# A flag from the low parts of the FFN weights: a running maximum by PSUM bank, and the branch on it five blocks earlier

**Profiler page.** How to read it: one execution, slowest core, us unless ns; L and a number is a source line. 1 busy time by engine, 2 the same in 40 slices (tenths; PEclk the granted TensorE clock), 3 DMA queues, 4 the chain that set the end, 5 groups by cost and what they waited for, 6 DMA issues and landing times.

```text
span 1768.7 us, 31589 instructions
## 1 busy us (share of the span) xinstructions
PE 1669.5 (94%) x9496; PEld 1086.3 (61%) x9496; DVE 1257.9 (71%) x2422; ACT 1118.2 (63%) x2122; POOL 1397.8 (79%) x903
## 2 busy tenths in 40 slices
PE   5787999999999999999999999999999999999986
PEld 4343666666666666666666666666666666666654
DVE  5655777777777777777777777777777777777643
ACT  1444667666666766666676666667666666766643
POOL 0365888888898888888988888898888889888883
PEclk9898999999999999999999999999999999999998
DMA  5555455445545544554554455455445544544200
GB/s 121 97 98 101 85 112 119 85 95 115 110 98 109 121 84 97 118 107 95 108 121 87 95 116 108 99 103 121 89 96 113 109 103 98 122 91 97 62 24 24
DMA packets 117115, 174.79 MB, mean 99 GB/s; under 512 B 18240, under 2 KB 54720, under 8 KB 116928
## 3 DMA queue, kind: packets, MB, share of 16 engines
q1 hardware_dynamic: 116928, 172.62, 47.5%
HBM read 53.02 MB, written 16.78 MB: 39 GB/s over the span
## 4 chain that ended last, share of the span: by engine, by line
PE 56%; issue 16%; POOL 11%; ACT 8%; DVE 6%; DMA 1%; SPq 0%; POOLq 0%; DVEq 0%; ACTq 0%
PE ps_f L698 10%; PE ps_st L623 9%; PE ps_f L712 9%; PE ps_pv L638 8%; PE ps_s L602 8%; POOL x L429 4%; POOL tile_sum L417 4%; PE ps_m L649 4%; ACT probs L819 3%; POOL hid_lo L447 3%; PE ps_m L680 2%; DVE row_neg L1003 2%; ACT x L838 1%; PE ps_m L669 1%; DVE hid L1060 1%
## 5 line engine op out<-in xcount | busy, mean ns | idle before, releaser
L1003 DVE TENSOR_REDUCE row_neg<-ps_s 128x1 f32<-128x512 f32 x1024 | 694.2, 683 | 299.0 <-PE ps_s L602 291.8
L819 ACT ACTIVATE probs<-ps_st 128x512 f32<-128x512 f32 x1024 | 602.1, 600 | 299.3 <-PE ps_st L623 252.6
L417 POOL TENSOR_TENSOR tile_sum<-tile_sum,probs 128x1024 f32<-128x1024 f32 x256 | 608.6, 2396 | 6.6 <-ACT probs L819 6.6
L623 PE MATMUL ps_st<-g_stack,k_stack 100*128 100x512 f32 x1024 | 451.5, 442 | 4.2 <-issue 3.5
L602 PE MATMUL ps_s<-k_stack,g_stack 98*128 98x512 f32 x1024 | 413.6, 405 | 29.5 <-DMA g_stack<-c_rows 11.9
L698 PE MATMUL ps_f<-x_t,gu_hi 128*128 128x512 f32 x1536 | 424.0, 399 | 5.4 <-DVE tanh_g L1050 3.2
L413 POOL TENSOR_TENSOR tile_sum<-probs 128x1024 f32<-128x1024 f32 x128 | 304.0, 2395 | 88.6 <-ACT probs L819 87.8
L698 PEld LDWEIGHTS ps_f<-x_t,gu_hi 128*128 128x128 f32 x1536 | 287.2, 189 | 80.8 <-DVE tanh_g L1050 6.2
L623 PEld LDWEIGHTS ps_st<-g_stack,k_stack 100*128 100x128 f32 x1024 | 194.7, 190 | 193.3 <-issue 137.7
L638 PE MATMUL ps_pv<-probs,x_v 128*32 128x512 f32 x2048 | 276.6, 613 | 0.0
L447 POOL TENSOR_TENSOR hid_lo<-hid,hid_hi 128x512 fp32r<-128x512 f32 x192 | 246.4, 1292 | 22.6 <-ACT hid_hi L860 22.6
(11 more groups left out here) (113 smaller groups left out, 1610.8 us busy)
## 6 DMA issues: line engine op xcount, KB each, us to landing
k_stack<-xt SPq DMA_DIRECT2D x256, 128.0 KB, 2.5
g_stack<-gt_hi SPq DMA_DIRECT2D x128, 256.0 KB
x_a<-in_L_attn_x SPq DMA_DIRECT2D x32, 512.0 KB, 7.7
k_stack<-xt SPq DMA_DIRECT2D x256, 64.0 KB, 2.1
g_stack<-gt_lo SPq DMA_DIRECT2D x64, 256.0 KB
x_v<-in_L_attn_x SPq DMA_DIRECT2D x64, 256.0 KB, 6.1
x_r<-in_L_attn_x SPq DMA_DIRECT2D x32, 512.0 KB, 7.0
out_x<-x SPq DMA_DIRECT2D x32, 512.0 KB, 2.6
```

What stands on the lines that cost most here:

```text
L417: nc.gpsimd.tensor_tensor(total, total, probs[:, here % RING, heads, :], ALU.add).then_inc(add_done, 1)
L623: mm(ps_st[:, j % 2, :], k_stack[0:ROWS, slot, k * P:(k + 1) * P], g_stack[0:ROWS, slot, :], start=True, stop=True).then_inc(st_ready, 1)
L819: nc.scalar.activation(probs[:, here % RING, j, :], ps_st[:, j % 2, :], ACT.Exp).then_inc(exp_done, 1)
L1003: v.tensor_reduce(row_neg[:, g, j, q:q + 1], ps_s[:, q % 2, :], AX.X, ALU.max, negate=True).then_inc(max_done, 1)
```

**Timings so far.**

- time, median of 3 runs: 1771.89 us (1771.05 to 1776.8)
- time of the profiled execution: 1770.49 us
- its span: 1768.7 us
- TensorE matmul busy (PE): 1669.5 us, 94%
- VectorE busy (DVE): 1257.9 us, 71%
- ScalarE busy (ACT): 1118.2 us, 63%
- GpSimd busy (POOL): 1397.8 us, 79%
- granted TensorE clock, whole span: 0.985
- granted clock, 140 to 150, 150 to 160, 160 to 170, 170 to 180 us: 0.79, 0.89, 0.60, 1.00

**Computes.**

```python
def lowrank(xh, U, V, b):
    return einsum('bshr,hdr->bshd', einsum('bshd,hrd->bshr', xh, V), U) + b
q, k, v = lowrank(xh, Uq, Vq, bq), lowrank(xh, Uk, Vk, bk), lowrank(xh, Uv, Vv, bv)
attn = softmax(einsum('bqhd,bkhd->bhqk', q, k) / DH ** 0.5)
x = layernorm(x + einsum('bhqk,bkhd->bqhd', attn, v).reshape(32, 512, 256))
gate = einsum('bsd,hd->bsh', x, w_gate / 127)      # integers from -127 to 127
up   = einsum('bsd,hd->bsh', x, w_up / 127)
x = layernorm(x + einsum('bsh,dh->bsd', silu(gate) * up, w_down / 127))
```

**Patch.** After each bank of low weights VectorE takes that bank's largest absolute value (128x512 to one column). At the end of block 17 it takes the maximum of the nine columns. TensorE's sum over the partitions becomes one matmul instead of two and moves into block 18; so does VectorE's copy of the sum. TensorE branches after block 18 instead of after block 23.

```diff
-        lo_max = sb("lo_max", [P, 2])
+        lo_part = sb("lo_part", [P, 3 * KD * HT * P // BANK])
+        lo_max = sb("lo_max", [P, 1])
...
+        FLAG_BLOCK = 2 * PREP_BANKS
...
             def sum_low_weights():
                 pe.wait_ge(lo_max_done, 1)
-                mm(ps_f[0:1, 0, 0:1], lo_max[:, 0:1], sum_into[:, 0:1], start=True, stop=False)
-                mm(ps_f[0:1, 0, 0:1], lo_max[:, 1:2], sum_into[:, 0:1], start=False, stop=True).then_inc(flag_mm, 1)
+                mm(ps_f[0:1, 0, 0:1], lo_max[:], sum_into[:, 0:1], start=True, stop=True).then_inc(flag_mm, 1)
...
-            def blocks(s, general):
-                for i in range(BLOCKS):
+            def blocks(s, general, part=range(BLOCKS)):
+                for i in part:
...
+                    if number == FLAG_BLOCK:
+                        sum_low_weights()
                     values(s, i)
...
-                    if s.trip is None and number == 2 * PREP_BANKS + 4:
-                        sum_low_weights()
...
-            blocks(Step(2), False)
+            step, upto = divmod(FLAG_BLOCK + 1, BLOCKS)
+            assert step == 2
+            blocks(Step(step), False, range(upto))
             pe.wait_ge(flag_done, 1)
             any_lo = pe.value_load(flag[0:1, 0:1].bitcast(I32))
 
             def rest(general):
-                for s in range(3, NB + 5):
+                blocks(Step(step), general, range(upto, BLOCKS))
+                for s in range(step + 1, NB + 5):
                     blocks(Step(s), general)
...
                 v.tensor_tensor(lo, ps_f[:, bank % 2, :], hi.bitcast(F32), ALU.subtract).then_inc(prep_t_lo, 1)
+                dve.wait_ge(prep_t_lo, bank + 1)
+                v.tensor_reduce(lo_part[:, bank:bank + 1], lo.bitcast(F32), AX.X, ALU.max,
+                                apply_absolute_value=True).then_inc(lo_part_done, 1)
 
             def largest_low_weights():
-                dve.wait_ge(prep_t_lo, PREP_BANKS)
-                v.tensor_reduce(lo_max[:, 0:1], gu_lo[:].rearrange("p w k n -> p (w k n)").bitcast(F32), AX.X, ALU.max,
-                                apply_absolute_value=True)
-                v.tensor_reduce(lo_max[:, 1:2], wd_lo[:].rearrange("p k n -> p (k n)").bitcast(F32), AX.X, ALU.max,
-                                apply_absolute_value=True).then_inc(lo_max_done, 1)
+                dve.wait_ge(lo_part_done, PREP_BANKS)
+                v.tensor_reduce(lo_max[:], lo_part[:], AX.X, ALU.max).then_inc(lo_max_done, 1)
...
+                    if s.trip is None and s.c * BLOCKS + i == FLAG_BLOCK:
+                        dve.wait_ge(flag_mm, 1)
+                        v.tensor_copy(flag[:], ps_f[0:1, 0, 0:1]).then_inc(flag_done, 1)
                     maxima(s, i, 3)
...
                         low_weights(number // 2)
-                    if s.trip is None and number == 2 * PREP_BANKS + 2:
-                        largest_low_weights()
-                    if s.trip is None and number == 2 * PREP_BANKS + 5:
-                        dve.wait_ge(flag_mm, 1)
-                        v.tensor_copy(flag[:], ps_f[0:1, 0, 0:1]).then_inc(flag_done, 1)
+                        if number == 2 * PREP_BANKS - 1:
+                            largest_low_weights()
```

More of the change, by code:

```diff
@@ L216, in build @@
         prep_t_lo = sem("prep_t_lo")
+        lo_part_done = sem("lo_part_done")
         lo_max_done = sem("lo_max_done")
```

**Outcome.** New time over old: 0.9960, so close to no change.

| | before | after |
|---|---|---|
| median | 1771.85 us (6 runs) | 1765.49 us (6 runs, 1763.76 to 1769.01) |
| ratio | | 0.9960, 95% interval 0.9946 to 0.9975 |
| profiled execution, span | 1768.7 us | 1762.0 us |
| mean granted clock of the profiled execution | 0.985 | 0.993 |

In a second comparison the changed kernel took 1766.43 us (11 runs) against 1771.13 us (16 runs): ratio 0.9976, interval 0.9965 to 0.9988. So the change makes the kernel faster: the medians differ by 6.4 and 4.7 us of 1771 us, and the two intervals together reach from 2.1 to 9.6 us.

A forecast was written before the change was run, and what follows sets the result against it. In the first 170 us no engine is full and the chain passes between engines; then TensorE is nearly always busy. Removed 6.7 us, added 3.7 us, so -3.0 us, and 1 us more from the clock: 1768.0 us, range 1763.0 to 1772.0.

The forecast's parts named there:

- The likeliest outcome named: Whole kernel: a time inside the 0.3% that counts as no change, chance 0.69, against faster 0.26 and slower 0.05.
- The stall of 5.08 us gives only 3.2 us: TensorE's idle time behind VectorE's two long reductions goes, but the next scores wait for copies of g: 3.2 us gained.
- Reductions in blocks 9, 13 and 17 hide, those of blocks 11 and 15 cost 0.75 us each: Blocks 9 to 17: a DMA wait takes up three reductions; two lie ahead of the next transpose of x, 1.5 us lost.
- The branch costs the same 3.5 us in block 18, and the wait of 2.33 us hides part of it: 2.2 us lost, with the reduction of block 17: Block 18: branch 3.5 us plus reductions of block 17 about 1 us, about half hidden by the wait: 2.2 us lost.
- The clock gives 1 us: Behind the old branch, 160 to 170 us, clock 0.60 of full: fewer idle stretches mean less low clock, 1 us gained.
- The other way that was named: Copies of block 20, late by the branch, bind block 23; low clock moves earlier: 1773 us; chance of slower 0.05.
- A shift in block 25 reaches the end: After the first 170 us TensorE is nearly always busy, so a shift at 170 us reaches the end.

**Why the prediction was right in its range, and where some of its sizes were wrong.**

The forecast was 1768.0 us, 1763 to 1772 us, by a sum of -3 us of work and -1 us of clock. The measured medians, 1765.5 and 1766.4 us, lie in the range and on the forecast side. The likeliest outcome named was less than 0.3% of change: the two comparisons gave 0.40% less, which is outside it, and 0.24% less, which is inside.

The main cause: the branch on the flag became cheaper, because the short reductions had the flag ready by block 18 without a stall ahead of it. In block 23 the branch cost 6.3 us: from the projection of that block to `make_g` of block 25 the kernel before took 13.6 us, and 7.3 us with the branch left out. In block 18 it costs 4.4 and 4.9 us up to the transposes of x in block 20, and 3.7 and 4.1 us by block 25 (two traces of the changed kernel, against one of the same kernel without the branch). By the medians of those kernels it cost 8.0 us before and costs 2.1 to 3.0 us now.

Where no branch stands, the short reductions bring little. The stretch from block 20 to 23, freed of the two long ones, became 2.7 and 3.1 us shorter, but the nine short ones take 1.9 and 2.8 us of that back ahead of block 16. With the branch left out of both kernels, the one with long reductions took 1763.8 us and the one with short ones 1763.4 us, which cannot be told apart. In two pairs of traces the changed kernel is 4.1 and 5.2 us ahead by block 25, from where on TensorE is nearly always busy.

Neither half alone came as far as the whole change (0.9960 and 0.9976 of the time before): the early branch with the long reductions ahead of it measured 0.9994 (0.9984 to 1.0004), and the short reductions with the branch in its old place 0.9984 (0.9973 to 0.9995; this interval overlaps that of the second comparison, 0.9965 to 0.9988).

Point by point:

- **The stall of 5.08 us gives only 3.2 us.** Right. The queue that issues the copies is busy with x for part of the time that the reductions lasted, so the copies of g start 3.1 us sooner behind the transposes of x, not 5.08 us, and a new wait of 3.08 us for them stands at the first scores of block 23. These scores come 3.5 and 4.0 us sooner behind the transposes of x in block 20 than before (15.9 us against 19.4 and 19.8 us). An idle stretch is worth what lies between it and the next thing that would have been waited for.
- **Reductions in blocks 9, 13 and 17 hide, those of blocks 11 and 15 cost 0.75 us each.** Right for the blocks that it names, with the sum too small. The scores of block 11 came 0.60 us later, as the scores of block 7 already had (0.65 us): block 9 was hidden, but the reduction of block 3 was not, and it had been left out. Those of blocks 11 and 15 then added 0.64 and 0.68 us. By block 16 the transposes of x were 1.92 us late in the first pair of traces and 2.8 us in the second, for 1.5 us forecast. Over all eight traces they start at 108.68 to 110.06 us with short reductions and at 104.96 to 106.76 us with long ones. The reduction of block 17, with the maximum of the nine, added 0.92 us, as forecast (1 us).
- **The branch costs the same 3.5 us in block 18, and the wait of 2.33 us hides part of it: 2.2 us lost, with the reduction of block 17.** This step failed, in its first half. TensorE idled 4.46 us at the branch, not 3.5 us. The hiding came as forecast: with the branch left out, 1.34 us of the wait of 2.33 us are left, as the reduction of block 17 has taken the rest. The first scores of block 19 started at 127.70 us, 5.08 us later than before; 1.92 us of that came from ahead of block 16, so 3.16 us were lost here for 2.2 us forecast. What the branch took from the end of VectorE's copy of the flag to the next matmul was 5.33 us here, and 4.1 us before. In the DMA view of the changed kernel, half a microsecond after 124.5 us:

```profile
GB/s 328 164 123 328 164 287 287 287 287 287 205 205 205 123 205 82 205 82 1352 0 82 0 123 0 82 0 82 0 82 0 41 82 41 41 0 41 41 0 0 0
...
q1 hardware_dynamic: 129, 0.06, 54.2%
q8 instruction: 1, 0.02, 14.9%
```

  In the kernel before, half a microsecond after 157.0 us, nothing else moves:

```profile
GB/s 0 0 0 0 0 0 0 0 0 1311 0 0 0 0 0 0 0 0 0 0 0 0 0 0 0 0 0 0 0 0 0 0 0 0 0 0 0 0 0 0
...
q8 instruction: 1, 0.02, 11.8%
```

  Each fence begins with the 40 equal slices of its half microsecond (0.0125 us each). The spike of 1352 GB/s is slice 19, at 124.73 us; that of 1311 GB/s is slice 10, at 157.11 us. They are one packet of instructions, 0.02 MB, and by the order of events the branch waited for it: the changed kernel without the branch has no such packet from 119 to 129 us, and in both kernels the first matmul follows 2.5 to 2.6 us later (127.36 and 159.61 us). But from the end of VectorE's copy of the flag (122.03 and 155.50 us) it is 2.70 us to the packet in the changed kernel, and 1.61 us before. In the changed kernel the packet lands while the copies of g run out, as the windows show (us, busy time of PE, PEld, DVE, ACT, POOL, granted clock, DMA share, GB/s):

```profile
119.00:125.00 6.00, 2.64 (x16) 0.83 (x14) 3.65 (x9) 1.62 (x3) 5.25 (x3) 1.00 1.08 134
125.00:127.00 2.00, 0.00 (x0) 0.00 (x0) 0.00 (x0) 0.00 (x0) 0.71 (x1) 1.00 0.00 0
127.00:130.00 3.00, 2.64 (x7) 1.59 (x7) 1.57 (x3) 1.67 (x4) 0.44 (x1) 0.64 0.03 6
```

  With the long reductions ahead of the early branch, the copies had landed when the flag came (DMA share 0.01 from 124 to 128 us), the packet came 1.6 us after the flag, and flag to matmul was 3.98 us; as the branch stands in the same block there, its place is not what makes it longer. So the wait that was to hide the branch is one for copies, and the profile counts the packet against the same 16 DMA engines as the copies. The order of events fits that the packet stood behind the copies, in second traces of both kernels too (2.7 us in the changed one, 1.6 us before, from flag to packet); no run changed the copies alone, so the cause of these 1.1 us is argued and not isolated. The Trainium skill, page "Runtime: NRT & Kernel Launch", section "Instruction fetch mechanics", says that a taken branch whose target lies outside the fetched window forces a DMA fetch of the target before execution goes on; the traces agree, with one such packet 2.4 to 2.8 us ahead of the first matmul behind each branch, and 4.0 to 5.4 us from flag to matmul.
- **The clock gives 1 us.** The size was too small. Of the 6.3 us that the branch cost in block 23, 3.49 us is idle time, and the other 2.8 us is what work at the lower of the two clock levels behind it took longer. In the kernel before:

```profile
156.00:159.00 3.00, 0.12 (x2) 0.00 (x0) 0.00 (x0) 0.00 (x0) 3.00 (x3) 0.79 0.02 5
159.00:168.00 9.00, 7.77 (x25) 4.41 (x26) 3.39 (x6) 3.11 (x6) 1.99 (x1) 0.50 0.16 34
```

  In the changed kernel, in the same blocks:

```profile
157.00:168.00 11.00, 9.23 (x51) 5.83 (x55) 7.50 (x13) 6.51 (x13) 5.03 (x3) 1.00 0.26 61
```

  The granted clock is 0.50 of full (1.2 GHz) for the 9 us behind the old branch, and 1.00 (2.4 GHz) in the changed kernel. Behind the new branch the clock is low too (0.64 from 127 to 130 us), but that took nothing back against the kernel before, which had a fall of its own there, behind its wait of 2.33 us: from the first scores of block 19 to the transposes of x in block 20 the kernel before took 7.66 us, the changed kernel 7.49 us, and the changed kernel without the branch 6.25 us. What did come back, as forecast, is behind the new wait in block 23: the clock is 0.50 there from 152 to 155 us, and from the first scores to the projection it takes 6.1 us, 5.3 us before, in both pairs. That leaves about 2.1 us for the clock.

  That the total fits is luck in part. By block 25, 4.0 us were forecast, and 4.1 and 5.2 us came. In the first pair the loss at the branch in block 18 was put 1.0 us too low and that of the short reductions 0.4 us too low; the gains on the stall and the clock, put 0.3 and 1.1 us too low, made up for both.
- **The other way that was named: the copies of block 20 bind block 23 entirely, and the low clock only moves.** It did not come. The copies do bind the scores of block 23, but the stretch became shorter all the same, and the low clock went. Its price of 1773 us does not follow from the forecast's own terms, which give about 1772 us (1771.9 - 3.5 + 3.7).
- **A shift in block 25 reaches the end.** Right for the two pairs: from there to the last 52 to 55 us they differ by 0.2 and 1.2 us over 1545 us. Over all kernels the spread there is 2.3 us, about half of what the change brings.

What stays open is the size beyond 4 to 5 us. The spans of the first pair differ by 6.7 us; 2.4 us of that lie in the last 52 to 55 us, where both do the same and the granted clock fell twice before (0.69 to 0.88 in four-microsecond windows) and not once after, up to TensorE's last matmul. As the kernel before took 52.6 us there in its second trace, this is not put down to the change. Whether the changed kernel gets such falls less often was not settled.

**What to carry to other kernels.**

Price a branch of TensorE by what stands behind it as well: here 9 us at half clock followed 3.5 us of idle time and cost 2.8 us more, so the branch cost nearly twice what the idle time alone suggests. Ask whether a wait that is to hide a branch is one for copies: here the branch took about 1.1 us longer with copies in flight, though that they were the cause was not isolated. Cutting a stall into small pieces elsewhere can cost as much as the stall: with the branch left out, long and short reductions took the same time within 0.4 us. And when a stall of one engine goes, look at the queue that would have run on through it: its next transfer sets how much of the stall comes back.

**What the runs showed of the hardware that was not expected.**

From VectorE's write of the flag to the first matmul behind the branch it took 4.1, 4.2, 4.4 and 4.0 us with the DMA engines idle (the kernel before, twice; short reductions with the old branch; long reductions with the early branch) and 5.3 and 5.4 us with the copies in flight (the changed kernel, twice); the load of the flag into the register is 0.49 us of it in each. The time ahead of block 20 moved by up to 4.2 us between traces of kernels that do the same there (127.06 to 131.30 us, three traces of kernels with the long reductions in block 20), more than most terms of the sum, so that single traces can be compared stretch by stretch but not by their ends.
